# Half of tile 0's gate products ahead of batch 1's last transposes, and a new order of three engines up to tile 4

## The edit

TensorE's eight gate products of tile 0 are split: those of columns 0 to 127 (batch 0) are issued in a new function, `gate_ahead`, after `attend(1)` and before `turn_x2(1)`; those of columns 128 to 255 stay in `gate_up(0)`. The calls of all three engines up to tile 4 stand in a new order; the instructions themselves, their number apart from the split products, and their waits stay as they were. The DMA queue's list is untouched.

```diff
 # ScalarE
             copy_ctxT(0)
-            copy_ctxT(1)
-            exp_q(1)
-            bend1(0, 1)
-            copy_expkT(0)
-            bend1(0, 2)
-            exp_k(1)
             bend6(0, 0)
             bend7(0, 0)
+            copy_expkT(0)
+            bend1(0, 1)
+            copy_ctxT(1)
+            bend1(0, 2)
+            exp_q(1)
+            exp_k(1)
             bend1(1)
+            normalise_b(0)
+            power2(1)
             copy_expkT(1)
-            power2(1)
             bend6(0, 1)
+            copy_xTa(0)
+            bend7(0, 1)
             bend6(0, 2)
-            bend7(0, 1)
+            bend1(2)
+            bend6(1)
+            normalise_b(1)
+            copy_xTa(1)
             bend7(0, 2)
-            normalise_b(0)
-            bend1(2)
-            normalise_b(1)
-            copy_xTa(0)
-            copy_xTa(1)
-            bend6(1)
             bend7(1)
             bend1(3)
             power2(3)
             silu_gate(0)
             bend6(2)
             bend7(2)
+            bend1(4)
             silu_gate(1)
-            bend1(4)
 # VectorE
...
+            log5(0, 1)
+            stats(1, 0)
             rden_q(1)
-            log3(0, 2)
+            shift(1, 0)
+            normalise_a(0)
+            weigh(0, 0)
+            soft_q(1)
             rsum_k(1)
...
             stats(1, 1)
-            weigh(0, 1)
+            copy_xTb(0)
             shift(1, 1)
             normalise_a(1)
-            log5(1)
-            copy_xTb(0)
+            weigh(0, 1)
+            power2(2)
             copy_xTb(1)
-            power2(2)
             weigh(0, 2)
             log3(2)
             weigh(1, 0)
+            weigh(1, 1)
             power4(2)
-            weigh(1, 1)
             log5(2)
+            weigh(1, 2)
+            gated(0)
             log3(3)
             power4(3)
-            gated(0)
             log5(3)
-            weigh(1, 2)
             weigh(2, 0)
             weigh(2, 1)
+            power2(4)
+            weigh(2, 2)
+            log3(4)
             gated(1)
-            power2(4)
-            log3(4)
-            weigh(2, 2)
             power4(4)
             weigh(3)
             log5(4)
 # TensorE
+            def gate_ahead(k):
+
+                pe.wait_ge(xTa_ready, 1)
+                pe.wait_ge(xTb_ready, 1)
+                pe.wait_ge(w_ready, weighed(k, 0))
+                for t in range(HT):
+                    pe.matmul(pGU[k][:, 0, 0:C], w[k][:, t * P:(t + 1) * P], xT[:, t, 0:C], start=(t == 0), stop=(t == HT - 1))
+
...
             turn_ctx(0)
             denominators(0)
+            turn_expk(0)
             turn_ctx(1)
-            turn_expk(0)
             spread_rden(0)
-            denominators(1)
             k_times_v(0)
             put_x(0)
             attend(0)
+            denominators(1)
+            spread_rden(1)
             turn_expk(1)
-            spread_rden(1)
+            turn_x2(0)
             k_times_v(1)
             put_x(1)
             attend(1)
-            turn_x2(0)
+            gate_ahead(0)
             turn_x2(1)
...
+                    first = C if k == 0 and g == 0 else 0
                     for t in range(HT):
                         a = g * GU + t * P
-                        i = pe.matmul(pGU[k % 2][:, g, :], w[k % SLOTS][:, a:a + P], xT[:, t, :], start=(t == 0), stop=(t == HT - 1))
+                        i = pe.matmul(pGU[k % 2][:, g, first:T], w[k % SLOTS][:, a:a + P], xT[:, t, first:T],
+                                      start=(t == 0), stop=(t == HT - 1))
```

More of the change, by code:

```diff
@@ L531, in _ @@
             stats(0, 0)
+            shift(0, 0)
             power2(0, 0)
-            shift(0, 0)
             max_k(0)
             log3(0, 0)
+            power4(0, 0)
+            log5(0, 0)
+            rden_q(0)
             stats(0, 1)
-            rden_q(0)
+            max_k(1)
+            soft_q(0)
             rsum_k(0)
+            power2(0, 1)
             shift(0, 1)
[L540 to L544, removed]
             log3(0, 1)
+            mask_kv(0)
+            power4(0, 1)
             power2(0, 2)
+            log3(0, 2)
+            log5(0, 1)
+            stats(1, 0)
             rden_q(1)
-            log3(0, 2)
+            shift(1, 0)
+            normalise_a(0)
+            weigh(0, 0)
+            soft_q(1)
             rsum_k(1)
-            power4(0, 1)
-            mask_kv(0)
             power4(0, 2)
-            log5(0, 1)
+            log3(1)
             log5(0, 2)
[L555 to L559, removed]
+            power4(1)
             mask_kv(1)
-            log3(1)
-            power4(1)
+            log5(1)
             stats(1, 1)
-            weigh(0, 1)
+            copy_xTb(0)
             shift(1, 1)
             normalise_a(1)
-            log5(1)
-            copy_xTb(0)
+            weigh(0, 1)
+            power2(2)
             copy_xTb(1)
-            power2(2)
             weigh(0, 2)
```

## What the kernel has to compute

```python
# x: (16, 128, 1024), ctx: (16, 128, 1024); 8 heads over the 128 rows, all float32
qh = softmax(heads(layernorm(x)), axis=3)        # over the 16 rows of a head
kh = softmax(heads(ctx), axis=1)                 # over the 1024 positions
kvs = einsum('bnhd,bnhe->bhde', kh, heads(ctx))
x = x + einsum('bnhd,bhde->bnhe', qh, kvs)
y = layernorm(x)
# 4-bit codes, one scale for every 64 input columns; inner width 2752
gate = y @ dequant(gate_codes, gate_scales).T
up   = y @ dequant(up_codes, up_scales).T
x = x + (silu(gate) * up) @ dequant(down_codes, down_scales).T
```

## Where the time went without the edit

| | before |
|---|---|
| median of 3 runs | 273.36 us (272.73 to 273.8) |
| the profiled execution, its own time | 273.38 us |
| its span on the slowest core (core 5) | 271.6 us |
| spans of the 8 cores | 269.0 to 271.6 us |
| TensorE matmul busy | 258.5 us (95%) |
| VectorE busy | 229.9 us (85%) |
| ScalarE busy | 229.7 us (85%) |
| mean granted clock of the cores | 0.981 to 0.987 |

### Profiler output for the unedited kernel

How to read it: one execution, slowest core, us unless ns; L and a number is a source line. 1 busy time by engine, 2 the same in 40 slices (tenths; PEclk the granted TensorE clock), 3 DMA queues, 4 the chain that set the end, 5 groups by cost and what they waited for, 6 DMA issues and landing times.

```text
span 271.6 us, 2773 instructions; the slowest of 8 cores (269.0 to 271.6 us)
## 1 busy us (share of the span) xinstructions
PE 258.5 (95%) x1064; PEld 190.8 (70%) x1064; DVE 229.9 (85%) x176; ACT 229.7 (85%) x126; POOL 8.3 (3%) x22
## 2 busy tenths in 40 slices
PE   7799938999799999999999999999999999999995
PEld 7696627868477687687686686686686786786661
DVE  1788999999899999999999999999899898655104
ACT  2688979999799999999999999999989979835400
POOL 7000020000000000000000000000000000000000
PEclk9999977999999999999999999999999999999999
DMA  6999899998999999999999999978664325000004
GB/s 156 312 338 351 328 294 363 300 322 340 369 279 365 382 353 346 348 389 367 337 337 371 351 338 342 349 324 291 232 232 176 118 67 201 2 0 0 0 0 154
DMA packets 9196, 71.48 MB, mean 263 GB/s; under 512 B 2272, under 2 KB 2272, under 8 KB 3680
## 3 DMA queue, kind: packets, MB, share of 16 engines
q1 hardware_dynamic: 8896, 70.79, 73.7%
q10 hardware_dynamic: 288, 0.52, 0.5%
HBM read 44.70 MB, written 1.05 MB: 168 GB/s over the span
## 4 chain that ended last, share of the span: by engine, by line
PE 76%; DMA 12%; DVE 5%; issue 4%; SPq 1%; POOLq 1%; POOL 0%; DVEq 0%
PE pair L718 47%; PE pair L741 24%; DMA scale<-in_scales 7%; DMA cs<-in_ctx 4%; DMA scale<-scale 2%; DVE w L513 2%; PE pair L651 1%; PE pair L643 1%; PE pair L668 1%; PE pair L614 1%; PE pair L734 1%; PE pair L631 1%; PE pair L662 1%; DVE w L485 1%; DVE w L506 1%
## 5 line engine op out<-in xcount | busy, mean ns | idle before, releaser
L718 PE MATMUL pair<-xT,w 128*128 128x256 f32 x688 | 153.8, 382 | 2.6 <-DVE w L513 1.6
L718 PEld LDWEIGHTS pair<-xT,w 128*128 128x128 f32 x688 | 131.5, 192 | 30.5 <-issue 13.2
L513 DVE SCALAR_TENSOR_TENSOR w<-w,scale 128x3072 f32<-128x3072 f32 (+2 forms) x28 | 73.6, 2631 | 5.2 <-ACT w L357 3.2
L741 PE MATMUL pair<-w,inter 128*128 128x512 f32 x168 | 75.6, 593 | 0.0
L336 ACT ACTIVATE w<-w 128x3072 f32<-128x3072 int32 (+2 forms) x24 | 60.1, 2504 | 6.5 <-DMA w<-in_codes 6.5
L350 ACT ACTIVATE w<-w 128x3072 f32<-128x3072 int32 (+2 forms) x24 | 60.2, 2512 | 1.5 <-DVE w L506 1.5
L357 ACT ACTIVATE w<-w 128x3072 f32<-128x3072 f32 (+2 forms) x24 | 60.3, 2518 | 0.7
L741 PEld LDWEIGHTS pair<-w,inter 128*128 128x128 f32 x168 | 31.8, 190 | 31.9 <-issue 30.9
L494 DVE TENSOR_SCALAR w<-w 128x3072 f32<-128x3072 f32 (+2 forms) x24 | 38.4, 1600 | 2.6 <-ACT w L343 2.1
L506 DVE TENSOR_SCALAR w<-w 128x3072 f32<-128x3072 f32 (+2 forms) x24 | 38.4, 1602 | 0.6
L500 DVE TENSOR_SCALAR w<-w 128x3072 int32<-128x3072 int32 (+2 forms) x24 | 38.3, 1597 | 0.1
(11 more groups left out here) (62 smaller groups left out, 84.3 us busy)
## 6 DMA issues: line engine op xcount, KB each, us to landing
w<-in_codes SPq DMA_DIRECT2D x20, 1536.0 KB, 9.6
scale<-scale SPq DMA_DIRECT2D x63, 384.0 KB, 4.5
scale<-in_scales SPq DMA_DIRECT2D x42, 192.0 KB, 5.4
w<-in_codes SPq DMA_DIRECT2D x3, 512.0 KB, 11.4
xs<-in_x SPq DMA_DIRECT2D x2, 512.0 KB, 7.1
cs<-in_ctx SPq DMA_DIRECT2D x2, 512.0 KB, 9.5
w<-in_half_codes SPq DMA_DIRECT2D x1, 1024.0 KB, 7.2
scale<-scale SPq DMA_DIRECT2D x3, 256.0 KB, 2.4
```

Of the source, the lines that this page charges most:

```text
L513: nc.vector.scalar_tensor_tensor(v, v, OFFSET, scale[k % SCALE_SLOTS][:, a:b], ALU.add, ALU.mult).then_inc(w_ready, 1)
L718: i = pe.matmul(pGU[k % 2][:, g, :], w[k % SLOTS][:, a:a + P], xT[:, t, :], start=(t == 0), stop=(t == HT - 1))
L741: i = pe.matmul(pX1[m][h], inter[k % 2][:, m * C:(m + 1) * C], w[k % SLOTS][:, a:a + WIDE], start=(k == 0), stop=(k == TILES - 1))
```

## Forecast, written ahead of the run

TensorE was taken to set the end, with tile 3 released by scales and VectorE's weighing: 69.05 + 3.37 + 0.1 = 72.5 us, as before. With 0 to 0.5 us gained, the forecast was 273.1 us, range 271.3 to 275.2 us.

## On the chip

Change in run time: +9.2%.

The changed kernel took 298.39 us (median of 5 executions, 296.95 to 299.72), the kernel before 273.8 us (median of 5, 272.73 to 277.42): a ratio of 1.0917, 95% interval 1.087 to 1.0963. That is 24.6 us slower.

What follows compares the result with a forecast made beforehand.

Steps and rivals of the forecast that it cites:

- the rest follows unchanged: After tile 3 starts at 72.5 us as before, everything later keeps its time; total gain 0 to 0.5 us.
- The strongest way to the other side: Longer idle time ahead of tile 3 drops the clock to 0.50, or ScalarE is late for tile 4: about 275.5 us.
- its main point: Tile 3's start waits for scales and VectorE's weighing, not attention: 69.05 + 3.37 + 0.1 = 72.5 us, as before.
- the scales release the weighing: Ahead of tile 3, scales arrive through the full DMA queue at about 69 us and let VectorE's 3.37 us weighing start.
- the lead: TensorE comes 2 to 4 us forward before tile 3, making its 1.58 us of idle time 3 to 5 us.

Runs made afterwards that it cites:

- the first comparison: The changed kernel against the kernel before, 5 executions each: 298.39 us against 273.8 us, ratio 1.0917.
- the third and fourth chip: Later comparisons beside fresh executions of the kernel before (301.31 and 301.43 us): the changed kernel, unaltered, took 299.8 and 299.46 us.
- the second chip: Later comparison of parts of the change against the kernel before (313.46 us): new orders without the split 315.65 us, split without new orders 315.45 us.

## Looking back

### Why the prediction was wrong

The forecast was 273.1 us, 271.3 to 275.2 us, with 0.53 on no difference. The measured 298.39 us lies far outside, 24.6 us above the time before.

**The main cause.** One or two pairs of cores ran at a granted clock of 0.81 for about 159 us (in the profiled execution cores 0 and 1, from 34 to 193 us). Such cores took 296.0 us in the mean, the others 270.5 us, and the slowest core is what is measured. A tile took the slowed core 12.60 us instead of 10.34 us; over 9.4 tiles from the start of tile 3 that is 21.3 us, and 2.1 us were lost ahead of tile 3. This estimate of 23.4 us stands against 22.8 us measured between that core and the undisturbed ones. The products are the same, and on the slowed core TensorE was busy all through the tiles (80.00 of 80 us from 100 to 180 us). The same changed kernel, with nothing altered but that the feed-forward products had zeros on one side, took 274.0 us beside 299.46 us with real values on the same chip, and none of 16 pairs was slowed instead of 42 of 48.

The Trainium skill has this in "TensorE: Matmul & The Clock Gate", Part 1: The HAM clock gate: a peak-current limiter takes the clock to 13/16 when three or more cores of a die run dense matmuls, and operands of zeros do not set it off. The 0.81 in the records and the run with zeros agree with that. The page has the whole die slowed and the level held while the load lasts; here pairs of cores were slowed, sometimes one pair of four in an execution, and the clock came back to 1.00 at 193 us with TensorE still 47.00 of 47 us busy. Here the measurement decides.

**The step that failed** is the one after tile 3 starts: "the rest follows unchanged". It took the clock of 1.00 that the trace of before shows on its slowest core from 45 us on for a property of the kernel. It was one of several outcomes: in later comparisons on three chips the unchanged kernel took 301 to 313 us, with 19 of 28, 96 of 100 and 76 of 76 pairs of cores slowed. How near the first chip was to that could not be read from a profile in which no core was at 0.81. The strongest way to the other side, a fall to 0.50 ahead of tile 3 with 275.5 us, named the clock but the wrong level, a trigger (idle time) that was not there when the clock fell to 0.81 at 34 us (TensorE had been busy for 4.00 and 3.73 of the 4 us before, on cores 0 and 1), and a tenth of the loss. Even where TensorE waited 2.56 us for tile 3, the clock did not fall to 0.50.

**What held.** Without the lowered clock the change is worth nothing, as forecast: undisturbed cores took 270.7 and 270.6 us with the change and 270.5 and 270.2 us without it, on two chips, and for the reason given in its main point: tile 3 waits for VectorE's weighing and not for attention. The weighing started at 67.7 to 70.1 us on the undisturbed cores of the first comparison (69.05 us forecast), and tile 3's products at 71.2 to 73.5 us (72.5 forecast), in the mean 0.9 us later than before. That the scales release the weighing held for core 6 alone (68.69 us, after 1.93 us of waiting for them) and for core 3 by 0.16 us; on the other four VectorE came to it from other work without a wait, so there its own list set the time.

**A term that was mis-sized.** TensorE was to be 2 to 4 us ahead before tile 3 and to wait 3 to 5 us there (1.58 us and the lead would make 3.6 to 5.6). It waited 0.54 to 2.56 us. On the undisturbed cores the block of tiles 0 and 1 did get shorter (12.38 us instead of 15.65 to 17.03, with an eighth of its work moved ahead and none of it at half clock any more). But it started at 44.2 us in the mean instead of 41.2 us, so only 1.0 us of lead was left at its end. That was used up by a new wait of 0.66 to 1.29 us for VectorE ahead of tile 2; the products of tile 2 start at 60.9 us in the mean, as before.

**Where the lead is not lost.** At 0.81 TensorE waits for nobody ahead of tiles 2 and 3, and the change pays a little: slowed cores took 296.8 and 297.1 us with it and 298.5 and 298.3 us without, cores that fell deeper left out. The whole kernel was 0.8% faster on one chip (ratio 0.9923, 0.9884 to 0.9962), and its median was 1.5 us lower on another. It takes both parts. On the first of these chips, where the kernel before took 301.43 us, the new orders without the split took 303.25 us (0.6% slower, ratio 1.0023 to 1.0092), and the split without the new orders 302.85 us (no clear difference, 0.997 to 1.0078).

**What stays open.** That the change is what brought the lowered clock on in the first comparison is not shown. There all five executions of the changed kernel had it, and none of the five of the kernel before can have had it for such a time, at 272.73 to 277.42 us; that speaks for a link on that chip. But on the three later chips the kernel before had it about as often as the changed one, or more often (19 of 28 against 18 of 24 pairs, 96 of 100 against 42 of 48), and on none of them was there an execution of the kernel before in which all cores escaped it. What can be said is where it began: on cores 0 and 1 the clock was 0.81 from 34 us on, while the early gate products started only at 38.4 us there and at 37.6 us at the earliest on any core, and in a kernel with the new orders and no early products one pair had it from 35 us at the latest as well. So the split products did not set it off in that execution. Whether the attention part in its new order did, or the state of the chip alone, no run tells, and where it began in the other four executions is not known. Of the 22 slowed pairs in the later profiles (those of the changed kernel and of either part alone) 21 fell to 0.81 between 49 and 57 us, amid the dense gate products.

### What to carry to other kernels

With all cores in dense float32 products, a profile at full clock may be one of several outcomes of the same kernel: look at the clock of every core in several executions, and on more than one chip, before a difference of 9% is put down to an edit. An unchanged time of the undisturbed cores (270.6 against 270.2 us here) and a run with zeros to multiply separate what the schedule does from what the clock does. And ask of a saving on TensorE at which clock it counts: here the change was worth nothing at 1.00, where VectorE and the scales came last, and 1.2 to 1.7 us at 0.81.

### What the runs showed of the hardware that was not expected

- A third level of TensorE's clock, 0.81, beside 1.2 GHz (0.50) and 2.4 GHz (1.00). It came on both cores of a pair at the same time (34 us on cores 0 and 1) and lasted about 159 us, though the load went on. On the third and fourth chip it lasted 159 to 163 us on the slowed pairs of every profile, whether it began at 34 us or at 55 us. On the second chip all eight cores were at it from 56 to 200 us with the new orders alone.
- How often it comes differs from one comparison to the next for the same kernel, on three chips: 19 of 28 pairs of cores on one, 96 of 100 and 76 of 76 on two others, with medians of 301.31, 301.43 and 313.46 us for a kernel that had measured 273.8 us.
- It depends on the values multiplied: 0 of 16 pairs with zeros in one operand, 42 of 48 with real values, at the same busy time of TensorE.
- A wait of 2.56 us of TensorE ahead of tile 3 did not lower its clock to 0.50: core 6 was at 1.00 all through.
